# Bf16 score stacks, maxima written on chip and a bias inside the up product, in a fused decoder layer on one core

**Profile.** How to read it: one execution, slowest core, us unless ns; L and a number is a source line. 1 busy time by engine, 2 the same in 40 slices (tenths; PEclk the granted TensorE clock), 3 DMA queues, 4 the chain that set the end, 5 groups by cost and what they waited for, 6 DMA issues and landing times.

```text
span 256.1 us, 4323 instructions
## 1 busy us (share of the span) xinstructions
PE 197.2 (77%) x1500; PEld 137.1 (54%) x1506; DVE 172.3 (67%) x371; ACT 146.8 (57%) x236; POOL 104.9 (41%) x201
## 2 busy tenths in 40 slices
PE   4883796899799989987987984948596887742675
PEld 3662694776588868765654562524253544220344
DVE  7243655444747544778858678888899995897751
ACT  7429368589444455343554522338394989725871
POOL 6202021111213222144125315846677577488850
PEclk9998899999999999999999999788687998996557
DMA  6846029326522590015661730642000000000011
GB/s 216 275 112 134 1 55 196 97 111 140 152 71 53 134 296 7 1 47 164 146 181 62 187 88 26 158 99 51 0 3 21 0 24 0 22 20 3 1 41 41
DMA packets 18357, 22.00 MB, mean 86 GB/s; under 512 B 1344, under 2 KB 14880, under 8 KB 18336
## 3 DMA queue, kind: packets, MB, share of 16 engines
q1 hardware_dynamic: 18336, 21.73, 31.7%
HBM read 12.19 MB, written 3.15 MB: 60 GB/s over the span
## 4 chain that ended last, share of the span: by engine, by line
PE 38%; DVE 25%; DMA 10%; ACT 8%; issue 7%; POOL 7%; SPq 3%; POOLq 0%; DVEq 0%; ACTq 0%
PE ps_g L975 12%; PE ps_g L965 7%; PE ps_t L1026 6%; PE ps_s L1009 6%; PE ps_v L1074 5%; DVE mx L785 4%; DMA ctx_st<-in_ctx 3%; DVE xs L828 3%; DMA q_st<-neg 3%; PE ps_s L1014 2%; DMA k_st<-k_lo 2%; DMA w_attn<-in_L_attn_w_qkv 2%; DVE y L758 2%; POOL sc L499 2%; DVE stats L745 2%
## 5 line engine op out<-in xcount | busy, mean ns | idle before, releaser
L631 ACT ACTIVATE probs<-ps_t 128x384 f32<-128x384 f32 (+1 forms) x96 | 49.0, 527 | 40.7 <-PE ps_t L1026 39.6
L782 DVE TENSOR_REDUCE mx<-ps_s 128x3 f32<-128x384 f32 x64 | 34.9, 555 | 28.7 <-PE ps_s L1014 28.4
L1026 PE MATMUL ps_t<-q_st,k_st 128*128 128x256 f32 x192 | 48.9, 339 | 4.4 <-DMA q_st<-neg 2.5
L484 POOL TENSOR_SCALAR_AFFINE_SELECT probs<-probs 128x512 f32<-128x512 f32 x32 | 20.7, 650 | 68.7 <-ACT probs L631 68.6
L1009 PE MATMUL ps_s<-k_st,q_st 128*128 128x256 f32 x192 | 41.3, 298 | 7.9 <-DMA k_st<-k_lo 4.4
L1026 PEld LDWEIGHTS ps_t<-q_st,k_st 128*128 128x128 f32 x192 | 31.1, 199 | 16.3 <-ACT probs L631 9.5
L1009 PEld LDWEIGHTS ps_s<-k_st,q_st 128*128 128x128 f32 x192 | 31.4, 202 | 9.9 <-DVE mx L782 4.8
L491 POOL TENSOR_TENSOR rstd<-var_e,root 128x2 f32<-128x2 f32 (+1 forms) x16 | 10.1, 630 | 39.6 <-DVE var_e L753 39.6
L785 DVE TENSOR_REDUCE mx<-ps_s 128x2 f32<-128x512 f32 x32 | 21.8, 683 | 4.2 <-PE ps_s L1009 4.0
L1014 PE MATMUL ps_s<-mask,identr 128*128 128x256 f32 x64 | 18.3, 287 | 0.0
L1074 PE MATMUL ps_v<-probs,v_one 128*32 128x256 f32 (+1 forms) x256 | 17.0, 338 | 1.1 <-POOL probs L484 1.0
(11 more groups left out here) (115 smaller groups left out, 404.9 us busy)
## 6 DMA issues: line engine op xcount, KB each, us to landing
ctx_st<-in_ctx SPq DMA_DIRECT2D x12, 256.0 KB, 4.0
q_st<-scratch SPq DMA_DIRECT2D x12, 256.0 KB, 4.1
w_raw<-in_L_ffn_w SPq DMA_DIRECT2D x2, 1024.0 KB, 6.6
q_st<-q_hi SPq DMA_DIRECT2D x8, 256.0 KB, 3.6
k_st<-k_hi SPq DMA_DIRECT2D x8, 256.0 KB, 4.5
xs<-in_x SPq DMA_DIRECT2D x4, 256.0 KB, 5.3
q_st<-q_lo SPq DMA_DIRECT2D x4, 256.0 KB, 4.2
k_st<-k_lo SPq DMA_DIRECT2D x4, 256.0 KB, 5.1
```

Source lines behind the costliest of these rows:

```text
L484: pool.affine_select(out=p, in_=p, compare_op=ALU.is_ge, fill=0.0, base=0, pattern=[[0, 2], [0, C], [1, P]], channel_multiplier=-1).then_i ...
L631: act.activation(prob(un, i), src, ACT.Exp, scale=SCALE1 if un.kind == "self" else SCALE2).then_inc(s["exp_done"], 1)
L782: dve.tensor_reduce(mx[:, un.u % 2, i, :], tile[:, P:512].rearrange("p (n k) -> p n k", n=3), AX.X, ALU.max).then_inc(s["s_free"], 1)
L1026: last = pe.matmul(tile[:, a:a + 256], k[:, n * P:(n + 1) * P], q[:, :], start=True, stop=True)
```

**Timings so far.**

| what | value |
|---|---|
| time, median of 3 | 258.61 us |
| the profiled execution, its own time / its span | 257.8 / 256.1 us |
| busy: PE, PEld, DVE | 197.2, 137.1, 172.3 us |
| busy: ACT, POOL | 146.8, 104.9 us |
| mean granted TensorE clock | 0.913 of full speed |
| chain that ended last | PE 38%, DVE 25%, DMA 10%, ACT 8%, issue 7%, POOL 7% |

**Reference program.**

```python
x = x + attn(layernorm(x), w_qkv, w_o)           # 16 heads, causal, scale 16**-0.5
x = x + xattn(layernorm(x), ctx, ctx)            # qh = q.reshape(b*8, 32, 256); kh, vh likewise
x = x + ffn(layernorm(x), w1, b1, w2, b2)

def bit_linear(x, w, b, dim_in):
    x_norm = simple_rms_norm(x, dim_in)
    scale = 127.0 / jnp.clip(jnp.max(jnp.abs(x_norm), axis=-1, keepdims=True), 1e-5)
    x_q = jnp.clip(jnp.round(x_norm * scale), -128, 127) / scale
    w_q = jnp.sign(w) * jnp.mean(jnp.abs(w))
    return jnp.einsum('bsd,od->bso', x_q, w_q) + b
def ffn(x, w1, b1, w2, b2):
    return bit_linear(gelu(bit_linear(x, w1, b1, 256)), w2, b2, 1024)
```

**Patch.**

- Self queries and keys are split into three bf16 parts (hi, mid, lo) and stacked as six products on 96 partitions; the parts are made by ScalarE, VectorE and GpSimd. The score products of a self unit leave out the columns that the mask removes (256 + 128 columns in place of 2 x 256, in both directions), and the mask is bf16.
- The maxima of a self unit are split by GpSimd into two bf16 rows, turned pair by pair by TensorE and written by ScalarE straight into the stack; those of a cross unit are written by VectorE. The small DMAs of the maxima are gone.
- The context is split on chip in its row form (ScalarE, VectorE) and then stacked by DMA; GpSimd's part of the split is gone, and so are the fills of the padding rows.
- The bias of the up product is a matmul of three rows (1/alpha times b1) in the same accumulation, in the PSUM banks of ps_t, and the GELU reads PSUM. VectorE's pass over ps_g with scale and bias is gone. The codes stay as rounded fp32 through their transposes, and the evacuation subtracts the rounding constant. The rounding of the hidden codes is on VectorE, and its second pass is gone.
- The load of w_qkv is cut in three, the first stacks are made for half of the heads at a time, there are 16 warm-up matmuls in place of 10, and PLACES and LAST are a new order.

```diff
 T_RING = 3
-WARM_UP = 10
+WARM_UP = 16
...
+        b1_st = sb("b1_st", [3, INNER], F32R)
+        alpha_inv = sb("alpha_inv", [P, C, 3], F32R)
...
+        with nc.sbuf_tensor("own_st", [P, 2, 2, HC, C, S], BF16) as own_st:
+            q_own, k_own = own_st[:, :, 0], own_st[:, :, 1]
...
+                if name == "q":
+                    pieces = (("hi", q_hi, (0, 1, 2)), ("mid", q_mid, (3, 4)), ("lo", q_lo, (5,)))
+                else:
+                    pieces = (("hi", k_hi, (0, 3, 5)), ("mid", k_mid, (1, 4)), ("lo", k_lo, (2,)))
+                for part, src, rows in pieces:
+                    sp.wait_ge(s[f"{name}_{part}_ready"], b + 1)
+                    for g in rows:
+                        sp.dma_start(st[g:MAXROW:SPREAD, b % 2, :, of], src[:, of]).then_inc(done, 16)
+            def cross_ones(b):
...
-            def max_rows(un, half):
-                wait_gen_done(sp, ("max", un.u, half))
-                n = un.heads // 2
-                if un.kind == "self":
-                    dst = q_st[MAXROW:MAXROW + 1, un.b % 2, n * half:n * (half + 1), un.c, :]
-                else:
-                    at = 4 * un.c + n * half
-                    dst = cross(q_st, un.b)[MAXROW:MAXROW + 1, at:at + n, :]
-                sp.dma_start(dst.bitcast(F32), neg[0:n, half].bitcast(F32)).then_inc(row_in[half], 16)
+                    sp.dma_start(cross("q", b)[g:MAXROW:3].bitcast(F32), regrouped(b, part, "d h c f")).then_inc(s["q2_in"][b], 16)
             sp.dma_start(xs[:, 0], x[0].rearrange("(c p) f -> p c f", p=P)).then_inc(x_in[0], 16)
...
+            for i in range(3):
+                sp.dma_start(wq_raw[:, 2 * i:2 * i + 2],
+                             w_qkv[i * D:(i + 1) * D].rearrange("(o p) f -> p o f", p=P)).then_inc(wqkv_in[i], 16)
             for b in range(1, B):
...
-            def lo_context(b, c):
-                pool.wait_ge(s["k2_hi_ready"], C * b + c + 1)
...
-                pool.tensor_tensor(k2, ctx_st[R2:2 * R2, 4 * c:4 * c + 4], k2.bitcast(F32),
-                                   ALU.subtract).then_inc(s["k2_ready"], 1)
-                pool.wait_ge(s["k2_ready"], C * b + c + 1)
...
+            def inverse_alpha(b, c):
+                v = sc[:, b, :, c:c + 1]
+                if C * b + c >= 2:
+                    wait_gen_full(pool, gen_of[("turn1", b - 1, c, 0)])
+                link(pool.tensor_tensor(v[:, 3], v[:, 15], w_inv[:], ALU.mult))
+                link(pool.tensor_copy(alpha_inv[:, c, 0:2], v[:, 3].to_broadcast([P, 2])))
+                pool.tensor_tensor(alpha_inv[:, c, 2:3], v[:, 3], alpha_inv[:, c, 0:1].bitcast(F32),
+                                   ALU.subtract).then_inc(s["alpha_inv_ready"], 1)
...
+            def split_rest(name, b):
...
+                wait_gen_done(pool, (name, b))
+                pool.tensor_copy(mid[:], rest[:]).then_inc(s[name + "_mid_ready"], 1)
+                pool.wait_ge(s[name + "_mid_ready"], b + 1)
+                pool.tensor_tensor(lo[:], rest[:], mid[:], ALU.subtract).then_inc(s[name + "_lo_ready"], 1)
+            def split_max(un, j):
+                pool.wait_ge(s["mx_ready"], 4 * un.u + j + 1)
+                of = slice(2 * j, 2 * j + 2)
+                both = mx[:, un.u % 2, of, 0:2]
+                link(pool.tensor_copy(mx_part[:, un.u % 2, of, :, 0], both))
+                pool.tensor_tensor(mx_part[:, un.u % 2, of, :, 1], both, mx_part[:, un.u % 2, of, :, 0],
+                                   ALU.subtract).then_inc(s["mx_split"], 1)
...
+            def negated(un, j):
+                k, tile = gen(("max", un.u, j))
+                wait_gen_full(act, k)
+                act.activation(row(un, j), tile[0:2, :].rearrange("p (h t) -> p h t", h=2), ACT.Copy,
+                               scale=-1.0).then_inc(gen_free[k % 2], 1)
...
             def gelu(b, c):
...
-                    wait_gen_done(act, ("up", b, c), i)
-                act.activation(hid_of(b, c), hid_of(b, c), ACT.Gelu).then_inc(s["gelu_done"], 1)
-                act.wait_ge(s["gelu_done"], C * b + c + 1)
+                    n = 2 * (C * b + c) + i + 1
+                    act.wait_ge(s["up_full"], n)
+                    act.activation(hid_of(b, c)[:, i * 512:(i + 1) * 512], t_tile(("up", b, c, i)), ACT.Gelu,
+                                   scale=sc[:, b, 9, c:c + 1]).then_inc(s["gelu_done"], 1)
+                act.wait_ge(s["gelu_done"], n)
                 act.activation(junk[:], hid_of(b, c), ACT.Square,
...
-            def rounded(b, c):
-                act.wait_ge(s["scale2_out"], C * b + c + 1)
-                act.activation(hid_of(b, c), hid_of(b, c), ACT.Copy, scale=sc[:, b, 12, c:c + 1],
-                               bias=ROUND).then_inc(s["round2_done"], 1)
...
                                       ALU.max).then_inc(s["s_free"], 1)
                 else:
-                    dve.tensor_reduce(mx[:, un.u % 2, i, 0:2], tile.rearrange("p (m n) -> p m n", m=2), AX.X,
+                    dve.tensor_reduce(mx2[:, un.u % 2, i, :], tile.rearrange("p (m n) -> p m n", m=2), AX.X,
                                       ALU.max).then_inc(s["s_free"], 1)
-                if un.kind == "self" and i % 4 == 3:
+                if un.kind == "self" and i % 2 == 1:
                     dve.wait_ge(s["s_free"], h + 1)
-                    of = slice(i - 3, i + 1)
-                    dve.tensor_tensor(mx_late[:, un.u % 2, of], mx[:, un.u % 2, of, 1], mx[:, un.u % 2, of, 2],
+                    of = slice(i - 1, i + 1)
+                    dve.tensor_tensor(mx[:, un.u % 2, of, 1], mx[:, un.u % 2, of, 1], mx[:, un.u % 2, of, 2],
                                       ALU.max).then_inc(s["mx_ready"], 1)
-            def negated(un, half):
-                k, tile = gen(("max", un.u, half))
+            def negated(un, j):
+                k, tile = gen(("max", un.u, j))
                 wait_gen_full(dve, k)
-                if un.u >= 1:
-                    dve.wait_ge(row_in[half], 16 * un.u)
-                n = un.heads // 2
-                dve.tensor_scalar(neg[0:n, half], tile[0:n, 0:256], -1.0, None, ALU.mult).then_inc(gen_free[k % 2], 1)
+                dve.tensor_scalar(row(un, j), tile[0:1, :].rearrange("p (h t) -> p h t", h=2), -1.0, None,
+                                  ALU.mult).then_inc(gen_free[k % 2], 1)
             def denominators(un):
                     dve.wait_ge(s["y2_out"][b - 1], 32)
...
-            def split_context(b, c):
-                dve.wait_ge(s["ctx_st_in"][b], 48)
-                cross_free(dve, b)
-                of = slice(4 * c, 4 * c + 4)
-                k2 = cross(k_st, b)
-                dve.tensor_copy(k2[0:MAXROW, of], ctx_st[:, of]).then_inc(s["k2_hi_ready"], 1)
-                if b == 0:
-                    dve.wait_ge(s["k2_hi_ready"], C * b + c + 1)
-                    dve.tensor_tensor(k2[R2:2 * R2, of], ctx_st[R2:2 * R2, of], k2[R2:2 * R2, of].bitcast(F32),
-                                      ALU.subtract).then_inc(s["k2_ready"], 1)
+            def split_context(b):
+                dve.wait_ge(s["ctx_hi_ready"], b + 1)
+                if b >= 2:
+                    dve.wait_ge(s["k2_in"][b - 2], 48)
+                dve.tensor_tensor(ctx_lo[:, b % 2], ctx_raw[:, b % 2], ctx_hi[:, b % 2].bitcast(F32),
+                                  ALU.subtract).then_inc(s["ctx_lo_ready"], 1)
...
             def codes(b, c):
                 dve.wait_ge(s["scale1_out"], C * b + c + 1)
-                link(dve.tensor_scalar(y3_m[:, c, :], y3[:, c, :], sc[:, b, 6, c:c + 1], ROUND, ALU.mult, ALU.add))
-                dve.tensor_scalar(y3_q[:, c, :], y3_m[:, c, :], -ROUND, None, ALU.add).then_inc(s["y3q_ready"], 1)
-            def up(b, c):
-                if (b, c) == (0, 0):
-                    dve.wait_ge(s["bias_in"], 32)
-                dve.wait_ge(s["alpha1_ready"], C * b + c + 1)
-                if b >= 2:
-                    dve.wait_ge(s["hq_ready"], C * (b - 2) + c + 1)
...
-                    k, tile = gen(("up", b, c), i)
-                    wait_gen_full(dve, k)
-                    dve.scalar_tensor_tensor(out=hid_of(b, c)[:, i * 512:(i + 1) * 512], in0=tile, scalar=sc[:, b, 9, c:c + 1],
-                                             in1=b1_all[:, i * 512:(i + 1) * 512], op0=ALU.mult,
-                                             op1=ALU.add).then_inc(gen_free[k % 2], 1)
+                dve.tensor_scalar(y3_m[:, c, :], y3[:, c, :], sc[:, b, 6, c:c + 1], ROUND, ALU.mult,
+                                  ALU.add).then_inc(s["y3m_ready"], 1)
...
-            def codes2(b, c):
-                dve.wait_ge(s["round2_done"], C * b + c + 1)
-                dve.tensor_scalar(h_q[:, c, :], hid_of(b, c), -ROUND, None, ALU.add).then_inc(s["hq_ready"], 1)
+            def rounded(b, c):
+                dve.wait_ge(s["scale2_out"], C * b + c + 1)
+                dve.tensor_scalar(hid_of(b, c), hid_of(b, c), sc[:, b, 12, c:c + 1], ROUND, ALU.mult,
```

(95 more changed lines are left out.)

348 lines of the change are left out of this document (200 added, 148 removed), and 8 rows, old and new, of the table PLACES.

**Estimate beforehand.** TensorE was taken to limit the self units, VectorE the cross units, and chains through GpSimd's small operations the end. Sum: 258.6 - 8 - 11 + 2 - 1 = 240.6, say 240 us, range 230 to 251 us.

**After the run.** New time over old: 0.926, so faster.

The changed kernel takes 237.44 us, median of four runs (237.13 to 238.57), against 257.31 us for the kernel before on the same chip. The ratio is 0.926, with a 95% interval of 0.917 to 0.935. The profiled executions span 235.6 and 256.1 us.

The account below looks back on a forecast made before the run.

Parts of the forecast that it names:

- Self units: Self units: narrower scores, dearer turns of the maxima and missing DMA waits together give 8 us less.
- Narrower scores: Self units: the scores drop 256 columns per head, 64 x 0.12 = 7.7 us less.
- The turns of the maxima: Self units: sixteen bf16 turns per unit replace four, 4 us back; maxima DMAs gone, about 4 us of waits saved.
- Cross units: Cross units: VectorE is the limit and loses over 20 us, TensorE gains about 9 us; 11 us counted as time.
- the bias pass: Cross units: VectorE loses this pass, 5.6 us and nearly the same for the other buffer, 11.4 us in all.
- the remaining pieces: Cross units: VectorE also loses its second code passes and most of the context split; GpSimd's 14 us context split goes.
- The contention with GpSimd: Cross units: residual add takes 1059 ns beside GpSimd's context split, 440 ns elsewhere; some 5 us of VectorE's time return.
- End: End: one bias pass less per chain but three more GpSimd operations; 2 us more.
- The three added GpSimd operations per block: End: they stand ahead of the first turn, near 1.5 us for each of three blocks.
- Opening: Opening: halves and a split load help, more small stack DMAs hurt; 1 us less.
- The many small stack DMAs: Opening: 24 small stack DMAs in place of 6 hurt; no size of their own given.
- The strongest contrary case: GpSimd's queue delays every self unit by 1.5 us, cross units gain nothing: 265 us; chance of slower 0.06.

**Why the forecast total held, and which of its steps did not.**

The forecast was 240 us (230 to 251), and 237.44 us was measured. The direction and the size were right, but the sum was right partly by luck: against their forecasts the self units came out 2.8 us better and the end 4.0 us better, the opening 4.0 us worse, and the cause it gave was only a part of the cause.

**The main cause of the outcome.** The 20 us come from new operations together with an order of steps that fits them; neither gives the gain by itself. Measured in four corners: old operations in the old order took 257 to 258 us, old operations in the new order 284.8 us (9% over the kernel before), new operations in the old order 263.5 us (2% over it), and new operations in the new order 237.4 us. The forecast was a sum of operations alone and put the order at nothing, without a reason. That is the step that failed, although the total did not show it. One of the corners is soft: the old operations in the new order needed places for steps that the new order does not have, and those were chosen and not tuned.

**Self units: 8 us forecast, 10.8 us measured.** Two sizes inside were off. Narrower scores were counted at 7.7 us; with full columns put back the kernel took 242.36 us, 3.6 to 4.9 us more, and the self stage grew by 4.3 us. So TensorE's column time does pace these units, but not in every gap. The turns of the maxima were counted as 4 us of TensorE time with 4 us of DMA waits in return; in the trace before, TensorE's matmuls waited 2.5 us for those DMAs, and not at all after. More weight lies in the places of the turns. With the new operations in the old order, where two pairs are turned at once, the self stage took 116.9 us, 9.7 us more than before the change; with only the turns moved to their new places that kernel went from 263.46 to 249.56 us. Which waits make up this loss is shown only in part: TensorE's matmuls stood 4.5 us ahead of the turns between 42 and 120 us, mostly for a ps_g bank, against 0.3 us in the new order. The new places in turn ask for a short path from turn to row. With the old DMA in the new order TensorE waited 17.8 us for the rows:

```profile
PE ps_t L1019 <- DMA q_st<-neg: 17.8, 12, 3.8
```

What the bf16 parts are worth by themselves was not tested.

**Cross units: 11 us forecast, 10.7 us measured.** The mechanism was that VectorE paces these units and is relieved of over 20 us of work. Over this stage its busy time fell by 9.4 us, from 70.7 of 85.5 us to 61.3 of 74.7, and over the whole kernel by 17.9 us. In the old order the new operations alone shortened this stage by 8.4 us, so it is mainly the operations that pay here. But the largest single piece named for it, the bias pass, is worth little: with it back on VectorE this stage had 4.6 us more of VectorE work and grew by 1.2 us, little more than two traces differ by anyway. VectorE's share of the stage is nearly what it was (83% before, 82% after), yet work added to it cost little, so that share alone does not say who sets the pace. TensorE is busy for 86% of the stage, against 76% before. Which of the remaining pieces (second code passes, context split, contention) carries the rest was not tested, nor was the granted clock, whose mean over this stage rose from 0.89 to 0.94. The contention with GpSimd that the forecast priced at 5 us of VectorE time is seen in the trace. The eight residual adds had a mean of 1059 ns before and 425 ns after, together 5.1 us less. Beside GpSimd's context split it looked like this before the change:

```profile
153.06 2.41 POOL L475 TENSOR_TENSOR k_st<-ctx_st,k_st 32x1024 fp32r<-32x1024 f32 x1 [1.32 <-DVE k_st L857]
153.94 1.81 DVE L828 TENSOR_TENSOR xs<-xs,ret 128x256 f32<-128x256 f32 x1
```

**End: 2 us more forecast, 2.0 us less measured.** The three added GpSimd operations per block were counted in full. TensorE's matmuls waited 0.5 us for them in all:

```profile
PE ps_g L1048 <- POOL alpha_inv L552: 0.5, 1, 0.5
```

With the bias pass put back in their place this stage took 39.6 us in place of 37.5. The order matters here too: with the new operations in the old order it took 40.1 us, 0.6 more than before the change.

**Opening: 1 us less forecast, 3.0 us more measured.** The many small stack DMAs were counted, but the cause lies ahead of them: a new GpSimd fill of two rows starts 0.03 us after VectorE's first normalising pass and holds it, and the pass after it ends 0.15 us behind the next fill; the pair took 5.57 us in place of 0.74. With the fills moved behind that pass the kernel took 231.61 us and the first score product started at 22.1 us, earlier than before the change (23.9 us). So the rest of the new opening (halves, split load, other fills, order) is worth 1.8 us once the fill is out of the way; its parts were not tested one by one.

**The strongest contrary case was GpSimd's queue, with 265 us:** every self unit waiting 1.5 us for it, 12 us in all, and no gain in the cross units. The kernel can indeed be that slow, 263.46 us in the old order, but not in that way: there only 1.6 us of the waits of TensorE's weight loads between 42 and 120 us were for GpSimd's split of the maxima, and the cross units gained 8.4 us. In the changed kernel 0.3 us of such waits were for it.

**What to carry to other kernels.**

Where every engine runs a fixed list, count an operation change and its place in the list as one change: here the new operations in the old places took 2% more than the kernel before, the old operations in the new places 9% more, and both together 7% less. After the busiest engine is relieved, price the next relief anew, because 9.7 us of VectorE time for the bias were then worth 1 to 4 us. Look at short constant fills on GpSimd as suspects whenever a VectorE pass beside them is several times its usual length.

**What the hardware showed.**

- A GpSimd fill of 2 partitions x 4096 bf16 took 3.51 us, one of 128 x 2048 fp32 took 1.83 us, and one of 1 x 2048 fp32 took 1.80 us (13.33 below). In these three the time follows the elements per partition (0.86 to 0.89 ns each), not the partitions and not the bytes: one row took as long as 128.

```profile
13.33 1.80 POOL L605 MEMSET early_st<- 1x2048 f32 x1
```

- Beside the same fill some VectorE passes were held and others not. A 128x256 normalising pass (one SBUF tensor in, fp32 to fp32, scalars per partition) took 3680 ns at most against a median of 408 ns, although it had started 0.03 us ahead of the fill, and a 128x2 one took 1.14 us in place of 0.17 us until the fill ended; two statistics passes inside the same fill took 0.76 us, their usual time. The Trainium skill, page "SBUF — State Buffer", section "Who interferes with whom", states that VectorE and GpSimd share a port pair as an exclusive lock, which `tensor_scalar` can take in its two-port modes and a VectorE instruction with one SBUF input outside these modes does not. The trace agrees as to which passes were held (3680 and 1140 ns against 0.76 us for two); in which mode they ran no trace shows. The same section says that a VectorE instruction with two SBUF inputs contends with a GpSimd one that reads SBUF, and the residual add of 1.81 us beside the context split, against a median of 434 ns in that kernel, agrees with that too.
- TensorE's granted clock fell behind a gap in the engine's own work. In the changed kernel TensorE was busy 2.02 of the 6 us from 118 to 124 us; from 124 to 128 us it was busy 3.76 of 4 us at a granted clock of 0.50, the level of 1.2 GHz, and from 130 to 140 us it was granted 1.00, the level of 2.4 GHz. The busy time of a long stretch does not tell the clock: in the kernel before, TensorE was busy 15.24 us at 1.00 from 140 to 160 us and 15.42 us at 0.74 from 180 to 200 us. How much of the gain is clock was not separated from the rest.
